# State space's chunk 0: SiLU in two halves, its rows modulated where they are turned in the experts' tail

## What was changed

Tiles 0 and 1 are scaled and shifted by the state space's modulation as ScalarE takes them from PSUM: four activations of 128x128 each instead of one copy of 128x512. The projections and gates of chunk 0 then read `first_h` in place, `modulate(0)` is gone, and later chunks' count on `h_done` falls by one. The products of the gate's row move from the head of TensorE's list to behind projection pair 1, and ScalarE's copy of them behind its pair 1. ScalarE's SiLU of chunk 0 is in two halves of four feature tiles. The first stands ahead of `modulate(1)`, the second where the whole stood, with the load of the exp and log tables behind it; the products of the small rows wait for the first half before feature tile 0 and for the second before tile 4.

```diff
--- before.py
+++ after.py
@@ -1192,7 +1192,14 @@
                 act.wait_ge(hn_mm, t + 1)
                 if c >= TSLOTS and t % TC == 0:
                     act.wait_ge(g.hn_stored[HN_SLOT[c]], 16 * HN_SLOT[1:c].count(HN_SLOT[c]))
-                nc.scalar.copy(hnt[:, HN_SLOT[c], :, at:at + P], ps_hn[t % len(ps_hn)].rearrange("p (k t) -> p k t", k=KT)).then_inc(hn_out, 1)
+                turned_rows = ps_hn[t % len(ps_hn)].rearrange("p (k t) -> p k t", k=KT)
+                if c >= 1:
+                    nc.scalar.copy(hnt[:, HN_SLOT[c], :, at:at + P], turned_rows).then_inc(hn_out, 1)
+                else:
+                    for k in range(KT):
+                        last = nc.scalar.activation(hnt[:, HN_SLOT[c], k, at:at + P], turned_rows[:, k], ACT.Identity,
+                                                    bias=g.mod[:, 1, SHIFT_A, k:k + 1], scale=g.mod[:, 1, SCALE_A, k:k + 1])
+                    last.then_inc(hn_out, 1)
 
             for n in range(TT + 4):
                 if 0 <= n - 1 < TT:
@@ -1465,7 +1472,7 @@
              "rwide_done rb_done normed_done bc_stored b_set wdt_done abs_done expneg_done soft_done relu_done "
              "delta_done du_done drive_stored decay_done dve_input pool_input scan_done carry_done read_done sum_done summed "
              "gate_mm gate_out gate_done ygate_done out_mm x3_done x3_stored xres_in").split())
-        row_mm, row_out, wout_gated, tap_done = sem("row_mm"), sem("row_out"), sem("wout_gated"), sem("tap_done")
+        row_mm, row_out, wout_gated, tap_done, half_done = (sem(n) for n in ("row_mm", "row_out", "wout_gated", "tap_done", "half_done"))
         gate_row = xout[:].rearrange("p k s -> p (k s)")[:, 0:D]
         rep_in = [sem("rep_even_in"), sem("rep_odd_in")]
         x_in = [sem("x_even_in"), sem("x_odd_in")]
@@ -1711,13 +1718,16 @@
                 if n >= 2:
                     pe.wait_ge(*released(*ORDER[n - 2]))
 
+            def rows_of(c):
+                return h[:, c % 2] if c >= 1 else first_h
+
             def project(c, pair):
-                if pair == 0:
-                    pe.wait_ge(h_done, c + 1)
+                if pair == 0 and c >= 1:
+                    pe.wait_ge(h_done, c)
                 for i in range(2):
                     m = (2 * pair + i) * P
                     for k in range(KT):
-                        last = nc.tensor.matmul(halves("proj", c, pair)[:, i], win[:, k, m:m + P], h[:, c % 2, k, :], start=(k == 0), stop=(k == KT - 1))
+                        last = nc.tensor.matmul(halves("proj", c, pair)[:, i], win[:, k, m:m + P], rows_of(c)[:, k, :], start=(k == 0), stop=(k == KT - 1))
                 last.then_inc(proj_done, 1)
 
             def convolve(c, pair):
@@ -1729,8 +1739,11 @@
                 last.then_inc(conv_done, 1)
 
             def rows(c):
-                pe.wait_ge(u_done, c + 1)
                 for t in range(DT):
+                    if c == 0 and t == 0:
+                        pe.wait_ge(half_done, 1)
+                    if t == (DT // 2 if c == 0 else 0):
+                        pe.wait_ge(u_done, c + 1)
                     last = nc.tensor.matmul(bank("rows", c)[0:ROWS, 0:SW], wx[:, t, :], u[:, c % 2, t, :], start=(t == 0), stop=(t == DT - 1))
                 last.then_inc(wx_done, 1)
 
@@ -1758,7 +1771,7 @@
                 for i in range(2):
                     m = DI + (2 * pair + i) * P
                     for k in range(KT):
-                        last = nc.tensor.matmul(halves("gate", c, pair)[:, i], win[:, k, m:m + P], h[:, c % 2, k, :], start=(k == 0), stop=(k == KT - 1))
+                        last = nc.tensor.matmul(halves("gate", c, pair)[:, i], win[:, k, m:m + P], rows_of(c)[:, k, :], start=(k == 0), stop=(k == KT - 1))
                 last.then_inc(gate_mm, 1)
 
             def output(c, m):
@@ -1828,13 +1841,17 @@
                 if kind == "out":
                     output(c, i)
 
-            for k in range(KT):
-                last = nc.tensor.matmul(psum[:, 7, k * P:(k + 1) * P], g.mod[:, 1, GATE_A, k:k + 1].to_broadcast([P, P]), g.ident[:],
-                                        start=True, stop=True)
-            last.then_inc(row_mm, 1)
+            def gate_rows():
+                for k in range(KT):
+                    last = nc.tensor.matmul(psum[:, 7, k * P:(k + 1) * P], g.mod[:, 1, GATE_A, k:k + 1].to_broadcast([P, P]), g.ident[:],
+                                            start=True, stop=True)
+                last.then_inc(row_mm, 1)
+
             for kind, c, i in FIRST:
                 if (kind, i) == ("proj", 0):
                     pe.wait_ge(g.win_in[0], 16)
+                if (kind, i) == ("proj", 2):
+                    gate_rows()
                 if kind == "rows":
                     pe.wait_ge(weights_in, 16 * 7)
                 if (kind, i) == ("gate", 0):
@@ -1864,11 +1881,9 @@
                 nc.scalar.preload_act_table_set("natural_log_exp_and_others")
 
             def modulate(c):
-                if c >= 1:
-                    act.wait_ge(x_in[c % 2], 16 * ((c + 1) // 2))
+                act.wait_ge(x_in[c % 2], 16 * ((c + 1) // 2))
                 for k in range(KT):
-                    src = h[:, c % 2, k, :] if c >= 1 else first_h[:, k, :]
-                    last = nc.scalar.activation(h[:, c % 2, k, :], src, ACT.Identity, bias=shift[:, k:k + 1], scale=scale[:, k:k + 1])
+                    last = nc.scalar.activation(h[:, c % 2, k, :], h[:, c % 2, k, :], ACT.Identity, bias=shift[:, k:k + 1], scale=scale[:, k:k + 1])
                 last.then_inc(h_done, 1)
 
             def copy_u(c, pair):
@@ -1993,20 +2008,23 @@
 
             act.wait_ge(zeroed, 2)
             exp_and_log()
-            modulate(0)
             act.dma_start(win[:, :, DI:], d["win"].rearrange("(k p) m -> p k m", p=P)[:, :, DI:]).then_inc(g.win_in[1], 16)
+            copy_u(0, 0)
+            copy_u(0, 1)
             act.wait_ge(row_mm, 1)
             nc.scalar.copy(gate_row, psum[:, 7, :]).then_inc(row_out, 1)
-            copy_u(0, 0)
-            copy_u(0, 1)
             copy_u(0, 2)
             copy_u(0, 3)
+            act.wait_ge(conv_out, DT // 2)
+            nc.scalar.activation(u[:, 0, 0:DT // 2], u[:, 0, 0:DT // 2], ACT.Silu).then_inc(half_done, 1)
             modulate(1)
             copy_gate(0, 0)
             copy_gate(0, 1)
             act.wait_ge(weights_in, 16 * 7)
             act.wait_ge(g.hn_stored[2], 16 * HN_SLOT[1:].count(2))
-            silu_u(0)
+            act.wait_ge(conv_out, DT)
+            nc.scalar.activation(u[:, 0, DT // 2:], u[:, 0, DT // 2:], ACT.Silu).then_inc(u_done, 1)
+            exp_and_log()
             copy_rows(0)
             inverse_rms(0)
             step_out(0, 0)
```

## The program it belongs to

```
h = layernorm(x) * (1 + ca) + sa                      # ca, sa: 512 values each, from mod of layer 1
proj = h @ W_in.T;  u, gate = split(proj, 2)          # 1024 features each
u = silu(conv1d(u, conv_w, taps 4) + conv_b)
dt, B, C = rmsnorm each of split(u @ Wx.T, [32, 48])  # 64 small rows
delta = softplus(dt @ Wdt.T + dt_bias)
state = exp(delta * A) * state + (delta * u) * B      # a scan over the tokens, 1024 x 16 states
y = (C . state + u * D) * silu(gate)
x = x + ga * (y @ W_out.T)
```

## Where the time went without the edit

| | |
|---|---|
| median of 3 runs | 1716.96 us (1713.76 to 1719.62) |
| the profiled execution's own time | 1714.88 us, span 1712.6 us, mean granted clock 0.882 |
| busy: PE, DVE, ACT, POOL | 84%, 77%, 66%, 54% of the span |
| last copy of turned rows in the experts' tail | 698.89 us, for 0.58 us |
| first instructions of the state space | 701.31 us (products of the gate's row and a memset) |
| DVE's convolution of chunk 0 | 712.28 to 727.66 us |
| first scan inputs of chunk 0 | 759.89 us, 8.50 us after DVE's last work, until the load `shared<-drive_rows` |
| 760 to 1600 us, DVE busy | 813.51 of 840.00 us |
| PEclk 705 to 707, 711 to 713, 725 to 729, 733 to 736 us | 0.50, 1.00, 1.00, 0.50 |
| DMA share 701 to 717, 717 to 723, 723 to 745 us | 1.00, 0.56, 0.01 |

### Profiler output for the unedited kernel

One profiled execution on the slowest core, in us unless ns is written; L12 is line 12 of the kernel. 1 busy time (PEld: TensorE's weight loads), 2 busy tenths in 40 slices (PEclk: granted clock), 3 DMA queues, 4 the chain that ended last, 5 costly groups with the idle time before them and its releaser, 6 DMA issues. The chain is left out here.

```text
span 1712.6 us, 26215 instructions
## 1 busy us (share of the span) xinstructions
PE 1439.4 (84%) x8892; PEld 778.3 (45%) x8892; DVE 1321.8 (77%) x2119; ACT 1130.9 (66%) x2281; POOL 927.7 (54%) x602
## 2 busy tenths in 40 slices
PE   5888999999976895768798898998999989947768
PEld 2541222222224443645466575665656656614422
DVE  2329999999408314527999999999999999999742
ACT  3323677777854333448787978879788797875347
POOL 0000000000010223457999999999999999999703
PEclk8875899999996897769799999999999999958869
DMA  6411112222028345833454554546455554554222
GB/s 256 166 37 43 34 29 78 78 79 83 4 49 296 109 137 194 297 87 86 112 140 101 138 133 113 136 112 140 120 126 126 124 125 105 132 124 116 64 102 99
DMA packets 153864, 198.28 MB, mean 116 GB/s; under 512 B 17743, under 2 KB 124407, under 8 KB 152195
## 3 DMA queue, kind: packets, MB, share of 16 engines
q1 hardware_dynamic: 141443, 162.88, 35.3%
q0 software_dynamic: 5168, 18.63, 3.3%
q10 hardware_dynamic: 7120, 15.09, 2.4%
HBM read 150.68 MB, written 45.82 MB: 115 GB/s over the span
## 5 line engine op out<-in xcount | busy, mean ns | idle before, releaser
L2089 DVE TENSOR_TENSOR_SCAN shared<-ssm_psum,ssm_state,shared 128x256 f32<-128x256 f32 x1024 | 675.0, 723 | 20.8 <-ACT ssm_state L1976 12.2
L1989 ACT ACTIVATE ssm_psum<-shared,ssm_a 128x256 f32<-128x256 f32 x1024 | 443.4, 468 | 157.6 <-DVE shared L2089 147.4
L1682 POOL TENSOR_TENSOR shared<-shared,ssm_bc 128x1024 f32<-128x1024 f32 x256 | 509.3, 2000 | 32.7 <-DVE shared L2089 14.5
L735 ACT ACTIVATE att_probs<-att_psum 128x1024 f32<-128x1024 f32 x256 | 248.3, 1021 | 75.5 <-PE att_psum L662 72.9
L1659 POOL TENSOR_TENSOR shared<-shared,ssm_bc 128x1024 f32<-128x1024 f32 x144 | 287.9, 2000 | 10.2 <-DMA shared<-drive_rows 10.2
L776 DVE TENSOR_REDUCE att_rowmax<-att_psum 128x1 f32<-128x512 f32 x448 | 277.5, 681 | 3.6 <-PE att_psum L635 1.9
L1805 PE MATMUL ssm_psum<-shared,ssm_select 128*32 128x256 f32 x2048 | 166.8, 416 | 81.1 <-POOL shared L1682 80.4
L604 POOL COPY att_v<-v_tokens 128x128 f32<-128x128 f32 x8 | 2.3, 292 | 299.1 <-ACT att_out L729 299.1
L635 PE MATMUL att_psum<-att_k,att_q 32*128 32x512 bf16 x448 | 138.1, 398 | 9.9 <-DVE att_rowmax L776 7.3
L1720 PE MATMUL ssm_psum<-ssm_h,late_weights 128*128 128x256 f32 x512 | 133.3, 422 | 8.7 <-ACT shared L1949 6.7
L2074 DVE TENSOR_TENSOR shared<-shared,ssm_psum 128x1024 f32<-128x1024 f32 x112 | 133.4, 1191 | 8.5 <-DMA shared<-drive_rows 8.5
(11 more groups left out here) (267 smaller groups left out, 1786.1 us busy)
## 6 DMA issues: line engine op xcount, KB each, us to landing
shared<-drive_rows SPq DMA_DIRECT2D x256, 256.0 KB, 4.4
qkv_wmod<-in_wmod SPq DMA_DIRECT2D x8, 1536.0 KB, 12.2
shared<-in_x SPq DMA_DIRECT2D x8, 1024.0 KB, 5.1
late_weights<-in_we SPq DMA_DIRECT2D x8, 1024.0 KB, 13.1
ssm_bc<-bc_rows SPq DMA_DIRECT2D x32, 256.0 KB
drive_rows<-ssm_delta SPq DMA_DIRECT2D x64, 128.0 KB, 1.7
drive_rows<-ssm_du SPq DMA_DIRECT2D x64, 128.0 KB, 1.8
sorted_results<-moe_y ACTq DMA_DIRECT2D x23, 256.0 KB, 2.0
```

Of the source, the lines that this page charges most:

```text
L735: nc.scalar.activation(probs[:, u % RING, :].rearrange("p (j t) -> p j t", j=2), ps_s[u % 2], ACT.Exp).then_inc(exp_done, 1)
L1682: nc.gpsimd.tensor_tensor(read(Q), drive(Q), bc[:, c % 2, 1, gr, :].unsqueeze(1).to_broadcast([P, J, SW]), ALU.mult).then_inc(read_done, 1)
L1989: nc.scalar.activation(ps_decay[n % HALF_BANKS][:, i], rep[:, s % 2, 0, j, :], ACT.Exp, scale=amat[:, t, gr, j:j + 1]).then_inc(decay_done, 1)
L2089: nc.vector.tensor_tensor_scan(drive(Q)[:, j, :], ps_decay[(2 * Q + j // 2) % HALF_BANKS][:, j % 2], drive(Q)[:, j, :], state[:, t, gr, j: ...
```

## Expected

Chunk 0's serial lead-in was taken as the bound, its saving passing to the end behind a busy VectorE. A 9.0 us gain, 1.0 of it the convolution's, less 1 us for the tail gave -8.0: 1709.0 us, range 1704.0 to 1714.0.

## Measured

Run time stayed within half a per cent, down by 0.47%.

The changed kernel takes 1708.3 us (median, 1707.26 to 1710.18) beside 1717.66 us for the kernel before; the ratio is 0.9953 with a 95% interval of 0.9942 to 0.9964. That is 8.1 us less by the ratio, 6.2 to 10.0 us by its interval; the two medians, of 6 runs each, lie 9.4 us apart. The profiled execution took 1708.31 us, with a span of 1706.5 us and a mean granted clock of 0.883.

The account below looks back on a forecast made before the run.

Parts of the forecast that it names:

- The small rows: Chunk 0's lead-in: last eight products take some 1.8 us at clock 1.00, ending near 729.7, 9.0 us earlier, convolution's 1.0 included.
- The convolution: Chunk 0's lead-in: projections start about 701.3, taps land at 711.22; convolution ends near 726.7 instead of 727.66, 1.0 us gained.
- its way to a slower time: Tail passes on its 2 us, earlier `win` load delays taps by more than chain gains; about 1723 us, slower 0.03.
- The tail: Before the state space: eight activations replace two copies, an estimated 2 us of ScalarE, mostly absorbed; 1 us charged.
- GpSimd as the next limit: After the small rows: GpSimd gates `wout` until 739.07, about when it would be wanted for `du`.
- the gain passes through: From 760 us VectorE is busy 813.51 of 840 us, so the lead-in's saving should reach the end.

## Looking back

### Why the prediction was right in its time and wrong in two of its steps

**The main cause.** Chunk 0's lead-in was a chain in which one SiLU over eight feature tiles stood between the convolution and the products of the small rows. In two halves, with the first eight products begun on the first, it ends sooner, and TensorE keeps its clock. With the halves alone on the kernel before, the first scan inputs came 6.9 us sooner and the time was 0.9965 of before; with SiLU whole again and the rest of the change kept, they came 0.7 us sooner and the time was 0.9985 of before (0.9976 to 0.9995). The whole change gains 7.4 us there, and 8.1 us (6.2 to 10.0) by the ratio of 0.9953.

**The small rows: right.** The prediction counted on the table load and the first half of SiLU leaving the chain, and on eight remaining products at the full clock. Measured from the state space's first memset, the last SiLU ends 3.0 us sooner: 1.28 us of table load, 0.85 us of SiLU (1.06 left of 1.91), and 0.85 us net because SiLU no longer waits until the gates are copied out (that wait shrank by 1.48 us, of which the later end of the convolution takes 0.63 us). Behind it the products took 1.94 us (1.8 forecast) where they took 6.09 us: 4.25 us with the hand-over. Together that is 7.25 us. Of the 4.25 us, an estimated 2.4 us is the clock (6.09 us less the 3.67 us that all 16 products took without an idle stretch, in the kernel with the halves alone) and 1.8 us is work moved ahead. In the kernel before, TensorE stood idle for 3.99 us and then ran at the granted level of 0.50 (1.2 GHz) for about the first 5.0 of the 6.09 us, 0.38 us for a product on average; in the changed kernel, after gaps of 0.47 and 1.21 us, it ran on at 1.00 (2.4 GHz), 0.24 us for one. With all 16 products waiting for the second half they took 6.49 us behind an idle stretch of 4.33 us, and the time rose by 6.1 us over the changed kernel. The Trainium skill, in TensorE: Matmul & The Clock Gate (Part 1: The HAM clock gate), says that throttled is the default state and that activity releases it; by that rule an idle stretch puts the engine back to the lower level, and the traces agree.

**The convolution: wrong.** The prediction took 1.0 us for a convolution that could start as soon as the taps were in, at 711.22 us, on the assumption that they would land when they did before. They landed later, and the convolution started and ended 0.6 us later after the first memset, not 1.0 us sooner: an error of 1.6 us. The last tap took 9.2 us from issue to landing instead of 7.5 us. With chunk 0's modulation gone from the head of its list, ScalarE issues the 2 MB load of the second half of the input weights 0.33 us after the first memset instead of 1.61 us, in a stretch where the DMA engines are full. Moving that one load ahead in the kernel before made the taps land 12.3 us after the memset, beside 9.9 us in the kernel before and 11.1 us in another with the load in its old place; holding it back in the changed kernel until they were in made them land after 6.6 us, and the first scan inputs came 2.8 us sooner. The prediction named this as its way to a slower time, but left it out of the sum. The Trainium skill, in DMA: Bandwidth & Descriptors (Queues, rings and completion order), says that each DMA engine goes round between the queue rows that have work; that fits a small load in one queue being slowed by a large one in another. The landing times of 4.2 us without the large load and 9.2 us beside it agree with that; no run here shows the turns themselves.

**The tail: wrong in size.** The prediction charged 1 us for the eight activations. They cost ScalarE 1.9 us more than the copies, and nothing of it reached the state space: from the first gather to the first memset it was 38.49 us before and 38.50 us after. VectorE's third and second adds from the end had waited 0.75 and 0.64 us for gathered rows before (at 689.41 and 691.54 us); in the changed kernel they started without a wait, and the last add stood at 693.33 us before and 693.32 us after. The tail's slack took the delay up. In the other three kernels with the activations the stretch was 38.38 to 38.90 us, in the other two with the copies 38.44 and 38.49 us.

**GpSimd as the next limit: close, but not reached.** The prediction had GpSimd done with gating `wout` about when it would be wanted for `du`. It was free of the gating of `wout` at 741.16 us and took up `du` at 741.46 us, 0.30 us later, when VectorE had `delta` ready: it did not hold the chain. It starts from the taps too, so later taps push it back as well.

**The sum.** Forecast were 9.0 us on the chain less 1 us in the tail. The traces show 7.4 us on the chain and 0.0 us in the tail: 1.6 us too much gain was forecast for the chain and 1.0 us too much cost for the tail, so the two misses nearly cancel. The time of 1708.3 us beside 1709.0 us forecast owes that to luck. That the gain passes through was right: from the first scan inputs to the end it was 952.7 us before and 953.7 us after.

### What to carry to other kernels

In a serial lead-in, split the one wide operation that stands between a slow producer and TensorE, and put the first part where its engine waits anyway: the table load goes with it, and the next engine gets work before the second part is done and, here, kept its clock. Price each waiting engine's first work after the wait at the clock it will have then: here that was as large a share as the work itself. When an instruction is taken out of a queue, look at what moves up behind it: a large load issued 1.3 us sooner delayed small ones that the convolution and GpSimd waited for.

### What the runs showed of the hardware

- Splitting an activation cost little: 128x2048 took 1.91 us, each 128x1024 took 1.06 us, 0.21 us more for both together. The Trainium skill, in ScalarE: Activation LUTs (What ACT_TABLE_LOAD costs), has 0.833 ns for an element and a fixed 186 ns for each ACTIVATE with immediate scale and bias, by which the halves would take an estimated 1.04 us each; the trace agrees.
- The convolution's taps are loads of 16, 4 and 4 KB. The last of them, 4 KB, took 4.2 us to land with the 2 MB load of weights held back, 7.5 and 8.7 us with that load issued behind the modulation, and 9.2 to 9.9 us in the four with it at the head of ScalarE's list.
- Before the 16 products of the small rows, idle stretches of TensorE of 3.99, 4.33, 4.73 and 5.95 us all ended with a granted clock of 0.50 for most of the products, which took 6.09, 6.49, 5.26 and 6.38 us; without an idle stretch the clock stayed at 1.00 and they took 3.67 us.
- Stages that the change doesn't touch vary between executions by more than some of its terms: the state space was reached at 699.3 to 703.9 us, and the final MLP took 88.0 us before, 88.1 us after, and 91.6 us in the profiled execution of the kernel with the halves alone. Marks counted from a common start showed what the spans didn't.
